# One compare for two digits of five blocks, a key stage that ends without its loads, and degrees ahead

### Which function is being tuned?

```python
msg = node_feats[src] + edge_feats
agg_sum = jax.ops.segment_sum(msg, dst, num_segments=N)
deg = jax.ops.segment_sum(jnp.ones(E), dst, num_segments=N)
agg_mean = agg_sum / jnp.maximum(deg, 1.0)[:, None]
h = (1.0 + eps[0]) * node_feats + agg_mean
h = relu(batchnorm(h @ W1 + b1, gamma1, beta1))
h = relu(batchnorm(h @ W2 + b2, gamma2, beta2))
...
deg = jax.ops.segment_sum(ones, row, num_segments=num_nodes)
dinv = jnp.where(deg > 0, jax.lax.rsqrt(jnp.where(deg > 0, deg, 1.0)), 0.0)
norm = -dinv[row] * dinv[col]
```

### What does the change do?

The two digit tables become one, with the two digits of a block side by side, and the two tables of row numbers become one of twice 128 rows (three rows of the first half are filled with -5). One compare makes both one-hot tables of five blocks, so a tile has five equal groups. The three slots of one-hot rows become two, each with two PSUM banks. The seven chunks of the tile before are spread over the five groups. SyncE and GpSimd no longer wait at the end of the key stage for the first feature and target loads; only the general path, which does not run here, waits for them. In the perceptron stage all degree products come ahead of the first turn.

```diff
-GW = 4
+GW = 5
...
-GSLOT = [g % 3 for g in range(NG - 1)] + [1]
-GSTART = 4
-SUMS, TURN, TBANKS, FEATS = 3, 4, 2, 7
+GSLOTS, GBANKS = 2, 2
+SUMS, TURN, TBANKS, FEATS = 6, 4, 2, 7
...
             sp.wait_ge(h_stored, 16)
             sp.wait_ge(key_stored, 16 * WROWS)
-            for landed in (q.feats_in0, q.feats_in1):
-                sp.wait_ge(landed, 16 * len(FC))
...
                 pool.wait_ge(gathered[j], 16)
-            for landed in (q.dk_in0, q.dk_in1):
-                pool.wait_ge(landed, 16 * len(FC))
...
+def chunks_at(g, count):
+
+    return range(g * count // NG, (g + 1) * count // NG)
...
+    def slot_of(odd, g):
+
+        return (odd + g) % GSLOTS
...
-        def group(i, g):
+        both_iotas = tiles3(b.iotas[:, :], 2).rearrange("p (t r) h -> p t r h", t=2)
+
+        def compare(to, at, blocks):
+            nc_to = to[:, 0:blocks * 2 * P * 2].rearrange("p (w t r h) -> p w t r h", h=2, r=P, t=2)
+            digit = b.digits[:, ds(at, blocks * 2 * HALF)].rearrange("p (w t h) -> p w t h", h=HALF, t=2)
+            return nc.vector.tensor_tensor(nc_to, digit.unsqueeze(3).broadcast_to([P, blocks, 2, P, HALF]),
+                                           both_iotas.unsqueeze(1).broadcast_to([P, blocks, 2, P, HALF]), ALU.is_equal)
+
+        def group(i, odd, g):
             w0, wn = GROUPS[g]
-            at = i * (HALF * WT) + w0 * HALF
-
-            dve.wait_ge(q.groups_used, i * NG + (last_in_slot(g) + 1 + GSTART))
-            compare(om[GSLOT[g]], b.mT, at, wn, b.iotaM[:, :])
-            compare(ol[GSLOT[g]], b.lT, at, wn, b.iotaR[:, :]).then_inc(q.groups_made, 1)
+            at, slot = i * (2 * HALF * WT) + w0 * 2 * HALF, slot_of(odd, g)
+
+            dve.wait_ge(q.groups_used, i * NG + (g + 1))
+            compare(hot[slot], at, wn).then_inc(q.groups_made, 1)
...
             for g in range(NG):
-                group(j + 1, g)
-                if g < s.NCH:
-                    sum_and_turn(nc, s, b, pe, j, g, q)
+                group(j + 1, odd, g)
+                for n in chunks_at(g, s.NCH):
+                    sum_and_turn(nc, s, b, pe, j, n, q)
...
-            degrees(0)
-            degrees(1)
+            for n in range(NCH):
+                degrees(n)
+
             def linear_1(n):
...
                 if n:
                     linear_1(n - 1)
-                if n + 2 < NCH:
-                    degrees(n + 2)
```

More of the change, by code:

```diff
@@ L127, in place @@
     digits = run(common, top, [
-        ("mT", P, G * HALF * WT, F16), ("lT", P, G * HALF * WT, F16),
-        ("iotaR", P, P * 2, F16), ("iotaM", P, s.M * 2, F16), ("goff", P, FN, F32), ("tfirst", P, G, F32),
+        ("digits", P, 2 * G * HALF * WT, F16),
+        ("iotas", P, 2 * P * 2, F16), ("goff", P, FN, F32), ("tfirst", P, G, F32),
         ("dk0", P, FN, I32), ("dk1", P, FN, I32), ("rel", P, FN, F32), ("hs", T, G * s.HW, F16)])
@@ L132, in place @@
     c_at = run(digits, top, [
-        ("om0", P, s.M * n0, F16), ("om1", P, s.M * n0, F16), ("ol0", P, P * n0, F16), ("ol1", P, P * n0, F16),
-        ("om2", P, s.M * n0, F16), ("ol2", P, P * n0, F16), ("oe", P, FN * FB, F32),
+        ("hot0", P, 2 * P * n0, F16), ("hot1", P, 2 * P * n0, F16),
+        ("oe", P, FN * FB, F32),
         ("stageh", T, s.HW, F32), ("stagef0", T, D, F32), ("stagef1", T, D, F32), ("rdeg", T, 2, F32),
@@ L137, in place @@
     c_at = (c_at + 63) // 64 * 64
-    run(digits, digits + 6 * T * n0 * 2, [
+    run(digits, digits + 4 * T * n0 * 2, [
         ("osrc", P, G * T, F16), ("geni", P, 2, I32), ("gen", P, 4, F32), ("genr", P, G, F32),
@@ L249, in copy_digits @@
     def copy_digits(engine, t):
-        view = (b.mT, b.lT)[t][:, :].rearrange("p (i w h) -> p i w h", h=HALF, w=WT)
+        view = b.digits[:, :].rearrange("p (i w t h) -> p i w t h", h=HALF, w=WT, t=2)
         for j in range(NB):
@@ L254, in copy_digits @@
                 at = (2 + 3 * t) * BANK + (j * HALF + h) * P
-                to, digit = view[:, j * s.TB:(j + 1) * s.TB, 0:WT, h], tiles3(ps[:, at:at + T], WT)
+                to, digit = view[:, j * s.TB:(j + 1) * s.TB, 0:WT, t, h], tiles3(ps[:, at:at + T], WT)
                 last = engine.activation(to, digit, ACT.Copy)
@@ L288, in _ @@
             nc.gpsimd.iota(b.wkey0[:, :], [[T, NB]], base=0, channel_multiplier=1, **io).then_inc(iotas_made, 1)
-            nc.gpsimd.iota(b.iotaR[:, :], [[1, P], [0, 2]], base=0, channel_multiplier=0,
+            nc.gpsimd.iota(b.iotas[:, 2 * P:], [[1, P], [0, 2]], base=0, channel_multiplier=0,
                            **io).then_inc(iotas_made, 1)
-            nc.gpsimd.iota(b.iotaM[:, :], [[1, G], [G, WN], [0, 2]], base=0, channel_multiplier=0,
+            nc.gpsimd.memset(b.iotas[:, 2 * s.M:2 * P], -5.0).then_inc(iotas_made, 1)
+            nc.gpsimd.iota(b.iotas[:, 0:2 * s.M], [[1, G], [G, WN], [0, 2]], base=0, channel_multiplier=0,
                            **io).then_inc(iotas_made, 1)
@@ L398, in _ @@
             link(nc.vector.tensor_scalar(b.rowend[:, :], b.rowmax[:, :], 0.5, 1.0 / WN, ALU.add, ALU.mult))
-            dve.wait_ge(iotas_made, 5)
+            dve.wait_ge(iotas_made, 6)
             wide_nw = NW + PADN
@@ L464, in last_user @@
     return n - slots if n >= slots else max(c for c in range(count) if c % slots == n) - count
-def last_in_slot(g):
-    same = [c for c in range(NG) if GSLOT[c] == GSLOT[g]]
-    return max([c for c in same if c < g], default=max(same) - NG)
+def chunks_at(g, count):
+    return range(g * count // NG, (g + 1) * count // NG)
 def sum_and_turn(nc, s, b, pe, i, n, q):
@@ L478, in sum_and_turn @@
     if n == 0:
-        pe.wait_ge(q.bt_made, (i + 1) * NG + GSTART)
+        pe.wait_ge(q.bt_made, (i + 1) * NG + GSLOTS)
         pe.wait_ge(q.sums_staged, i + 1)
@@ L496, in start_counts @@
     act.sem_inc(q.c_stored, TBANKS)
-    act.sem_inc(q.bt_made, GSTART)
+    act.sem_inc(q.bt_made, GSLOTS)
     act.sem_inc(q.sums_staged, 1)
@@ L592, in sorted_counts @@
     N, G, D, E, M = s.N, s.G, s.D, s.E, s.M
-    om, ol = (b.om0, b.om1, b.om2), (b.ol0, b.ol1, b.ol2)
+    hot = (b.hot0, b.hot1)
     fx, dk = (b.fx0, b.fx1), (b.dk0, b.dk1)
@@ L596, in sorted_counts @@
     NF = len(FC)
-    assert G % 2 and s.NCH <= NG
+    assert G % 2 and NG % 2
+    def slot_of(odd, g):
+        return (odd + g) % GSLOTS
     def by_pairs(engine, step):
@@ L651, in hots @@
             nc.vector.tensor_tensor(tiles3(b.oe[:, c0 * FB:c1 * FB], FB), wide(b.rel[:, c0:c1], FB),
-                                    tiles3(b.iotaR[:, :], 2)[:, 0:FB, 0].unsqueeze(1).broadcast_to([P, c1 - c0, FB]),
+                                    tiles3(b.iotas[:, 2 * P:], 2)[:, 0:FB, 0].unsqueeze(1).broadcast_to([P, c1 - c0, FB]),
                                     ALU.is_equal).then_inc(q.hots_made, 1)
@@ L656, in tile @@
             for g in range(NG):
-                group(i, g)
+                group(i, odd, g)
                 if g == 0:
@@ L661, in tile @@
                     hots(i, g - 1)
+                if joins and g == 2:
+                    join_sums(nc, s, b, dve, i - 2, q)
                 if joins and g == 3:
-                    join_sums(nc, s, b, dve, i - 2, q)
+                    join_features(nc, s, b, dve, i - 2, odd, q)
                 if joins and g == 4:
-                    join_features(nc, s, b, dve, i - 2, odd, q)
-                if joins and g == 5:
                     mean_of(nc, s, b, dve, i - 2, odd, q)
@@ L682, in tensor, with group @@
     def tensor(pe):
-        pe.sem_inc(q.groups_used, GSTART)
+        pe.sem_inc(q.groups_used, GSLOTS)
         pe.sem_inc(q.feats_used, 2)
-        def group(i, g):
-            pe.wait_ge(q.bt_made, i * NG + (last_in_slot(g) + 1 + GSTART))
+        def group(i, odd, g):
+            pe.wait_ge(q.bt_made, i * NG + (g + 1))
             pe.wait_ge(q.groups_made, i * NG + (g + 1))
+            slot = slot_of(odd, g)
             for w in range(GROUPS[g][1]):
-                at = GSLOT[g] * BANK + w * P
-                o_m = tiles3(om[GSLOT[g]][:, w * M * HALF:(w + 1) * M * HALF], HALF)
-                o_l = tiles3(ol[GSLOT[g]][:, w * P * HALF:(w + 1) * P * HALF], HALF)
+                at = slot * GBANKS * BANK + w * P
+                o_m = tiles3(hot[slot][:, 2 * w * P * HALF:(2 * w * P + M) * HALF], HALF)
+                o_l = tiles3(hot[slot][:, (2 * w + 1) * P * HALF:(2 * w + 2) * P * HALF], HALF)
                 for h in range(HALF):
@@ L714, in tensor @@
         for g in range(NG):
-            group(0, g)
+            group(0, 0, g)
             if g == 3:
@@ L734, in scalar, with move_group @@
     def scalar(act):
-        def move_group(i, g):
+        def move_group(i, odd, g):
             w0, wn = GROUPS[g]
-            act.wait_ge(q.groups_used, i * NG + (g + 1 + GSTART))
-            at = GSLOT[g] * BANK
+            act.wait_ge(q.groups_used, i * NG + (g + 1 + GSLOTS))
+            at = slot_of(odd, g) * GBANKS * BANK
```

(20 more changed lines are left out.)

### What did one profiled run look like?

How to read it: one execution, slowest core, us unless ns; L and a number is a source line. 1 busy time by engine, 2 the same in 40 slices (tenths; PEclk the granted TensorE clock), 3 DMA queues, 4 the chain that set the end, 5 groups by cost and what they waited for, 6 DMA issues and landing times. The chain is left out here.

```text
span 1062.5 us, 26557 instructions
## 1 busy us (share of the span) xinstructions
PE 889.0 (84%) x9002; PEld 581.1 (55%) x9002; DVE 696.1 (66%) x1785; ACT 314.6 (30%) x772; POOL 91.9 (9%) x181
## 2 busy tenths in 40 slices
PE   2148778787876696699999999999999999999994
PEld 2137677676765554545545556555555555545552
DVE  4758988999995126766656646666656466666653
ACT  0425766666665044311011013111111311101110
POOL 2411221212110400100000000000000000000000
PEclk9999999999999556799999998999999989999997
DMA  6444544545450210000000000000000000000001
GB/s 205 112 125 122 154 128 117 165 120 162 118 163 9 74 26 6 31 2 1 1 1 0 0 1 1 0 0 1 0 0 0 1 0 0 0 1 0 0 30 30
DMA packets 37835, 50.66 MB, mean 48 GB/s; under 512 B 19327, under 2 KB 24000, under 8 KB 37777
## 3 DMA queue, kind: packets, MB, share of 16 engines
q1 hardware_dynamic: 24927, 44.13, 13.4%
q10 hardware_dynamic: 8338, 4.39, 1.5%
q0 software_dynamic: 4512, 1.51, 1.0%
HBM read 42.62 MB, written 7.39 MB: 47 GB/s over the span
## 5 line engine op out<-in xcount | busy, mean ns | idle before, releaser
L1288 PE MATMUL ps<-C,vs 125*128 125x500 f16 (+1 forms) x2625 | 519.5, 355 | 0.9 <-DVE vs L1471 0.9
L1288 PEld LDWEIGHTS ps<-C,vs 125*128 125x128 f16 x2625 | 243.4, 98 | 246.6 <-issue 8.4
L1373 ACT ACTIVATE other<-ps 64x250 f32<-64x250 f32 (+1 forms) x195 | 71.4, 366 | 485.1 <-PE ps L1288 476.1
L1401 DVE TENSOR_TENSOR sum<-ps,other 64x250 f32<-64x250 f32 (+1 forms) x195 | 79.0, 405 | 148.9 <-ACT other L1373 145.3
L695 PE MATMUL ps<-om,ol 128*128 128x125 f16 x1250 | 105.5, 225 | 67.0 <-DVE ol L625 66.1
L625 DVE TENSOR_TENSOR om<-mT,iotaM 128x1000 f16<-128x1000 f16 (+1 forms) x175 | 107.5, 614 | 31.6 <-PE ps L695 19.5
L742 ACT ACTIVATE C<-ps 125x500 f32 (+3 forms) x175 | 98.9, 566 | 97.2 <-PE ps L695 96.8
L695 PEld LDWEIGHTS ps<-om,ol 128*128 128x128 f16 x1250 | 80.5, 100 | 80.0 <-ACT C L742 63.8
L625 DVE TENSOR_TENSOR ol<-lT,iotaR 128x1024 f16<-128x1024 f16 (+1 forms) x175 | 109.4, 625 | 0.0
L510 ACT ACTIVATE C<-ps 125x500 f32 (+3 forms) x175 | 94.0, 540 | 11.2 <-PE ps L489 11.0
L483 PE MATMUL ps<-hs,C 125*128 125x129 f16 x625 | 70.9, 224 | 5.0 <-ACT stageh L517 4.2
(11 more groups left out here) (178 smaller groups left out, 711.3 us busy)
## 6 DMA issues: line engine op xcount, KB each, us to landing
fx<-in_edge_attr_dram SPq DMA_DIRECT2D x50, 352.0 KB, 3.5
fx<-in_edge_attr_dram SPq DMA_DIRECT2D x25, 384.0 KB, 3.9
fx<-in_edge_attr_dram SPq DMA_DIRECT2D x25, 320.0 KB, 3.5
key_dram<-keyf SPq DMA_DIRECT2D x4, 512.0 KB, 9.1
key_dram<-keyf ACTq DMA_DIRECT2D x4, 512.0 KB, 8.8
dk<-in_dst_dram POOLq DMA_DIRECT2D x50, 5.5 KB, 2.9
xa<-in_x_dram SPq DMA_DIRECT2D x1, 781.2 KB
h_dram<-xca SPq DMA_DIRECT2D x1, 781.2 KB
```

The source lines that it names most:

```text
L1288: last = nc.tensor.matmul(ps[:, at:at + kn * T], source[:, k * 2 * D:(k + 1) * 2 * D], b.C[:, k * s.NP + k0 * T:k * s.NP + (k0 + kn) * T], ...
L1373: last = nc.scalar.activation(other[n % 2][to_row:to_row + D, 0:w], ps[row:row + D, at + k * T:at + k * T + w], ACT.Copy)
L1401: last = nc.vector.tensor_tensor(total[n % 2][row:row + D, 0:w], ps[row:row + D, at + k * T:at + k * T + w], other[n % 2][row:row + D, 0:w ...
```

### How fast was the old version?

| what | value |
|---|---|
| time, median of 3 runs | 1057.77 us (1056.0 to 1063.07) |
| the profiled execution's own time | 1064.17 us |
| its span | 1062.5 us |
| TensorE matmul, busy | 889.0 us (84%) |
| VectorE, busy | 696.1 us (66%) |
| ScalarE, busy | 314.6 us (30%) |
| VectorE busy in 260 to 290 us (count stage) | 28.61 of 30 us |
| TensorE busy in 260 to 290 us | 23.01 of 30 us |
| TensorE's granted clock, 260 to 290 us | 1.00 |
| TensorE's granted clock, 350 to 380 us (perceptron) | 0.50 |

### What happened to the run time?

Change in run time: -4.1%.

The changed kernel takes 1016.86 us (median of 4 runs, 1015.17 to 1017.24), beside 1060.42 us (1056.0 to 1065.09) for the kernel before in the same comparison: a ratio of 0.9586, with a 95% interval from 0.9537 to 0.9634. It is 43.6 us faster. The profiled execution took 1015.17 us, its span is 1013.5 us against 1062.5 us.

What follows compares the result with a forecast made beforehand. Bounds: VectorE's pace in the count stage, the last load's landing in the key stage, degree products on the perceptron's path. Savings of 20, 3.5 and 10 us sum to 33.5 us, forecasting 1024 us, range 1008 to 1040.

Steps and rivals of the forecast that it cites:

- Count stage, 20 us forecast: Count stage, paced by VectorE: fewer compares and less waiting for TensorE save 0.8 us a tile, 20 us over 25 tiles.
- the fixed cost of a compare: Count stage: about 0.09 us paid per compare; five compares instead of fourteen save nine such costs, 0.8 us a tile.
- the wait at the short compare: Count stage: short compare's wait for TensorE, 0.6 us a tile, should mostly go; two slots give some back.
- its 0.8 us a tile: Count stage: total saving taken for each tile, 20 us over 25 tiles.
- Key stage, 3.5 us forecast: End of key stage: no longer waiting for the last load to land, which TensorE needs only later, saves 3.5 us.
- Perceptron, 10 us forecast: Perceptron: 425 degree products moved ahead need 12 us, 10 us of it fits TensorE's idle time: 10 us less.
- the moved products run 2 us beyond the idle time: Perceptron: the 425 degree products moved ahead need 12 us, of which 10 us fit into TensorE's idle time.
- The sum is 33.5 us: Whole kernel: savings of count stage, key stage and perceptron added, 33.5 us, for a forecast of 1024 us.
- The rival, that the wider pattern loses VectorE's rate: Count-stage compares: at 1.0 ns a column, 6.4 us more a tile, kernel about 1190 us; slower by over 1%: chance 0.05.
- TensorE's clock after the denser products, the main doubt: Clock of TensorE after the denser products: named the main doubt in the size of the gain; no size given.

### Why was the prediction right in its verdict and incomplete in its sum?

The kernel became 43.6 us faster, 1016.86 us against 1060.42 us. The prediction had 33.5 us less (1024 us, with a range from 1008 to 1040) in three terms: 20 us in the count stage, 3.5 in the key stage, 10 in the perceptron. The largest cause is the count stage, with about 20 of the 43.6 us: fewer compares and shorter waits took a tile from 10.63 to 9.74 us. But 11 us came from a fourth place that the prediction did not have, the Chebyshev stage.

- **Count stage, 20 us forecast.** Right in mechanism, and near in size. A tile went from 10.63 to 9.74 us, 22 us over 25 tiles, and the stage from 278.3 to 252.5 us in the traces; about 3 us of that are two tiles that took 12.0 us in the profiled run of before, at a lowered clock. With what the three other causes cost when each was undone by itself, 4.3, 8.2 and 11.1 us, the runs leave it 20 us; no run undid the count stage alone. The prediction took 0.09 us for the fixed cost of a compare; it is 0.07 us (two compares in place of one moved the next start from 1.40 to 1.47 us), so the compares of a tile gave 0.55 us and not 0.72 (0.8 us less 0.08 us for added columns). It took the wait at the short compare, 0.6 us a tile, for mostly gone, with some given back by two slots. That 0.6 us was an average with one wait of 2.1 us in it, in a tile at a lowered clock; the others were 0.49 us, 0.31 us are left, and 0.18 us went. Another 0.16 us a tile the prediction did not have: before, every second tile was 0.33 us longer, with a wait at its first compare that no signal explains, and after it is gone; no run takes this apart. So its 0.8 us a tile, against 0.89 measured, came near in part by luck. Fewer compares and equal groups are not two separate gains. With two compares for each group of five, the tile lost 0.35 us of VectorE's time, got 0.15 us back in shorter waits, and the kernel took 1021.5 us. With one compare but groups of four blocks and a single one, in two slots, it took 1057.4 us: VectorE waited 44.5 us for TensorE in the stage, against 9.0 us with five equal groups and 19.5 us before the change, with three slots.
- **Key stage, 3.5 us forecast.** Right. With the waits for the first loads put back, the first compare started 3.7 us later and the kernel took 4.3 us more. Not foreseen was that ScalarE's copies into the common digit table take 289 ns a copy in a row instead of 182, which made VectorE's last flag about 0.35 us later. Between the two traces, in which other work ahead of the copies was 0.45 us later too, the start of counting moved by 3.3 us.
- **Perceptron, 10 us forecast.** Right in mechanism, a little too large: 8.2 us by the run with the degrees put back, 8.1 us by the traces. The prediction let the moved products run 2 us beyond the idle time of TensorE. They ended 3.5 us after VectorE began to deliver, 1.4 us of it because TensorE stopped twice among them, for 0.98 and 0.42 us, with no signal to wait for.
- **"The sum is 33.5 us" is the step that failed.** It took the stages that the diff does not touch as unchanged. The Chebyshev stage became 11.3 us shorter in the traces, with the same instructions. VectorE had waited 12.7 us in six places at the start of the repeated loop body, with no signal behind it; after, 0.6 us. In each of the three stretches with these waits the queue that loads instructions moved two packets; after, none. TensorE idled behind the waits, and in two of the three layers its clock fell afterwards (granted at 0.74 and 0.83 after 1.9 us of idle time; after 1.66 us in the other layer it stayed full). The three rounds with the waits, one in each layer, took 3.7, 1.8 and 3.8 us longer than without, 9.3 of the 11.3 us. The cause is VectorE's code ahead of the loop, which sets the loop's place in the program. The change made that program 67 instructions shorter, so the loop of 282 instructions starts at instruction 509 of the built program and not at 576. With 67 instructions added to a branch that never runs, the changed kernel took 1027.9 us, 11.1 us more, and the waits were back (8.3 and 4.5 us). With 72 taken from the same branch of the kernel before, it took 1051.4 us instead of 1061.6, and the waits were gone. The instruction queue moved 39 and 38 packets in the two kernels with the waits, 25 and 26 in the two without.
- **The rival, that the wider pattern loses VectorE's rate, did not happen.** 1280 more columns cost 665 ns (1481 less 816), 0.52 ns each.
- **TensorE's clock after the denser products, the main doubt, was no issue there.** It stayed at half (0.50) in the perceptron, as before. It mattered in two other places: behind the waits of the Chebyshev loop, and in single tiles of the count stage.

The Trainium skill has a rule for the fourth cause ("Runtime: NRT & Kernel Launch", section "Instruction fetch mechanics"): instructions are loaded in blocks of 256, two blocks are held, and a jump back to a block that is not held must wait for its load. The six waits at the jump back and the packets of the instruction queue during them agree. Which blocks the 282 instructions cover at either place no run shows. The second wait of each pair comes about eight instructions into the body of the built program. An estimate from the Trainium skill's figure of 256: if a block ends there, the body reaches over three blocks (8, 256 and 18 instructions), and one that starts 67 instructions earlier reaches over two. A third place, instruction 544 in the kernel with two compares for each group, was free of the waits; by the same estimate it reaches over two.

What stays open: the instructions added and taken away changed the whole length of VectorE's program as well as the place of the loop, and no run moved one without the other. Open is also whether TensorE's clock falls in single tiles of the count stage because of TensorE's idle time. It fell in three places before, eight tiles with groups of four, none with equal groups, so it goes along with the waits; nothing tested it by itself. Groups of four with one compare and three slots were not tried, so the loss of 40.6 us is shown for groups and slots together, not for the groups alone.

### What carries over to other kernels?

When two engines hand small groups to and fro, look at where the other engine has its longest extra piece of work, and whether the next group is long enough to cover it: here groups of four and one in two slots waited 1.3 us a tile, groups of five 0.3. Work that needs nothing fresh belongs into the time in which an engine only waits for a load, as long as it fits there: here moving the degree products there gained 8.2 us. When a change alters the number of instructions of an engine, compare the stages that it does not touch as well, and look for waits without a signal at the start of loop bodies; padding a branch that never runs tells at once whether the place of the code is the cause.

### What did the runs show of the hardware?

- The same instructions of a loop took 11.1 us more when VectorE's program ahead of them was 67 instructions longer, and 10.2 us less in the kernel before when it was 72 shorter, both in code that was not run. In the kernels with the waits, the instruction queue moved two packets during each pair of them.
- A late VectorE cost TensorE twice in two of three layers: 1.9 us of idle time, then 1.7 us because the clock was granted below full for the next products. After 1.66 us of idle time, in the other layer, the clock stayed full.
- In the row of degree products TensorE paused after product 242 (0.98 us) and after another 128 (0.42 us), with no signal to wait for. 128 products are 256 instructions, a weight load and a matmul each. Another instruction queue (q8) moved four packets between 320 and 334 us, one about every 4 us; that the pauses are waits for them no run shows.
- ScalarE's copies of 128 x 125 digits took 289 ns a copy in a row, in place of 182 ns, when they wrote into every fourth place instead of every second.
